# Row-sum reciprocals of a softmax moved from VectorE to GpSimd, as a power of minus one

## The diff under test

The reciprocal of a tile's row sums leaves VectorE's stream, with all its 512 places there. GpSimd takes it at the head of `normalise`, as the row sum to the power of minus one, with a new constant column of -1.0; it waits for ScalarE's exponential, makes the power, waits for its own result, and multiplies. The multiplication, a tensor_tensor with the reciprocal broadcast along the row, becomes a tensor_scalar with the reciprocal as a scalar of each partition.

```diff
-        nhalf = sb("nhalf", [P, NT])
+        nhalf = sb("nhalf", [P, NT + 1])
...
-            def reciprocal(j, i):
-
-                dve.wait_ge(s_exp, pl.since(("s", i), S0))
-                nc.vector.reciprocal(rsm[:, j % 2, i:i + 1], sm[:, j % 2, i:i + 1]).then_inc(s_rec, 1)
-
...
-            nc.vector.memset(nhalf[:, :], -0.5)
+            nc.vector.memset(nhalf[:, 0:NT], -0.5)
+            nc.vector.memset(nhalf[:, NT:NT + 1], -1.0)
...
                 score(2, 0)
                 score(2, 1)
                 if not last:
-                    reciprocal(2, 0)
                     rotate(0, 0)
                     turn(2)
-                    reciprocal(2, 1)
                     score(2, 2)
                     rotate(0, 1)
-                    reciprocal(2, 2)
                     rotate(1, 0)
...
             def normalise(j, i):
                 o, w = i * (i + 1) // 2 * P, (i + 1) * P
+                pool.wait_ge(s_exp, pl.at("s", S0 + 1))
+                nc.gpsimd.tensor_tensor(rsm[:, j % 2, i:i + 1], sm[:, j % 2, i:i + 1], nhalf[:, NT:NT + 1], ALU.pow).then_inc(s_rec, 1)
                 pool.wait_ge(s_rec, pl.at("s", 1))
-                nc.gpsimd.tensor_tensor(pr[:, j % 2, o:o + w], pr[:, j % 2, o:o + w],
-                                        rsm[:, j % 2, i:i + 1].broadcast_to([P, w]), ALU.mult).then_inc(p_norm, 1)
+                nc.gpsimd.tensor_scalar(pr[:, j % 2, o:o + w], pr[:, j % 2, o:o + w], rsm[:, j % 2, i:i + 1], None,
+                                        ALU.mult).then_inc(p_norm, 1)
                 pl.done("score")
```

More of the change, by code:

```diff
@@ L1448, in _ @@
                 score(0, i)
-                if i:
-                    reciprocal(0, i - 1)
-            reciprocal(0, NT - 1)
             def group(g, first, last, more, x_loads=0):
@@ L1464, in group @@
                         score(1, i)
-                        if i:
-                            reciprocal(1, i - 1)
                     rope(3, 0)
-                    reciprocal(1, NT - 1)
                     rope(3, 1)
@@ L1475, in group @@
                     score(1, 1)
-                    reciprocal(1, 0)
                     score(1, 2)
                     turn(2)
-                    reciprocal(1, 1)
                     if last and more:
@@ L1483, in group @@
                         row_stats(1)
-                    reciprocal(1, 2)
                     project(0)
@@ L1492, in group @@
                     turn(3)
-                    reciprocal(1, 3)
                     if last and more:
@@ L1521, in group @@
                     rotate(1, 1)
-                    reciprocal(2, 3)
                     rotate(2, 0)
@@ L1548, in group @@
                 score(3, 1)
-                reciprocal(3, 0)
                 if not last:
                     rotate(3, 0)
-                reciprocal(3, 1)
                 if last and more:
@@ L1558, in group @@
                     rotate(3, 1)
-                reciprocal(3, 2)
                 turn(3)
@@ L1563, in group @@
                     ready(g + 1)
-                reciprocal(3, 3)
                 if not last:
@@ L1582, in group @@
                     rope(1, 0)
-                    reciprocal(0, 0)
                     score(0, 2)
-                    reciprocal(0, 1)
                     rope(1, 1)
                     score(0, 3)
-                    reciprocal(0, 2)
                 else:
@@ L1598, in group @@
                 context(3)
-                if not last:
-                    reciprocal(0, 3)
             def batch(b, more):
```

## What the kernel has to compute

```python
scores = jnp.einsum('bhqd,bhkd->bhqk', q, k) * scale
scores = jnp.where(causal[None, None], jnp.float32(-1000000000.0), scores)
probs = jax.nn.softmax(scores, axis=-1)
ctx = jnp.einsum('bhqk,bhkd->bhqd', probs, values)
ctx = ctx.transpose(0, 2, 1, 3).reshape(b, s, NH * HD)
return ctx @ W_o + b_o
```

## The kernel as it stood

| | before |
|---|---|
| median of 3 runs | 2360.08 us (2357.8 to 2364.37) |
| the profiled execution's own time | 2363.19 us |
| its span | 2361.3 us |
| TensorE matmul busy | 2209.1 us (94%) |
| VectorE busy | 1641.7 us (70%) |
| ScalarE busy | 921.0 us (39%) |
| GpSimd busy | 872.8 us (37%) |
| granted TensorE clock, mean | 0.978 |

### Its profile

One profiled execution on the slowest core, in us unless ns is written; L12 is line 12 of the kernel. 1 busy time (PEld: TensorE's weight loads), 2 busy tenths in 40 slices (PEclk: granted clock), 3 DMA queues, 4 the chain that ended last, 5 costly groups with the idle time before them and its releaser, 6 DMA issues.

```text
span 2361.3 us, 36698 instructions
## 1 busy us (share of the span) xinstructions
PE 2209.1 (94%) x12834; PEld 1868.1 (79%) x12834; DVE 1641.7 (70%) x5531; ACT 921.0 (39%) x2286; POOL 872.8 (37%) x1174
## 2 busy tenths in 40 slices
PE   5879999999999999999999999999999999899987
PEld 1258888888878888788888887788887888788876
DVE  3348776777776776677867777777767778777763
ACT  2225443344533444244434445244442444344441
POOL 2124343344344332443433442443424434444412
PEclk8889999999999999999999999999999999999997
DMA  8961222422233221322233222332222322332212
GB/s 323 376 199 42 76 77 103 141 93 77 84 128 97 83 77 68 123 97 77 83 119 135 77 77 95 117 104 77 77 100 102 99 93 83 143 90 83 82 60 104
DMA packets 80134, 256.26 MB, mean 109 GB/s; under 512 B 10096, under 2 KB 10256, under 8 KB 77904
## 3 DMA queue, kind: packets, MB, share of 16 engines
q1 hardware_dynamic: 76368, 242.00, 29.4%
q0 software_dynamic: 3584, 11.91, 1.4%
HBM read 222.81 MB, written 31.08 MB: 108 GB/s over the span
## 4 chain that ended last, share of the span: by engine, by line
PE 54%; DVE 26%; ACT 11%; DMA 4%; issue 3%; POOL 2%; POOLq 0%; DVEq 0%; SPq 0%
PE mb L483 11%; PE mb L485 11%; PE mb L484 11%; DVE pT L1229 4%; DVE sk L1212 4%; ACT pr L909 3%; PE sk L483 3%; PE sk L484 3%; PE sk L485 3%; DVE nb L1215 3%; PE mb L582 2%; PE mb L555 2%; DMA acc<-in_wmod 2%; PE sk L570 2%; PE sk L571 2%
## 5 line engine op out<-in xcount | busy, mean ns | idle before, releaser
L1689 POOL TENSOR_TENSOR pr<-pr,rsm 128x128 f32<-128x128 f32 (+3 forms) x512 | 371.0, 726 | 1034.4 <-DVE rsm L1223 1032.7
L909 ACT ACTIVATE pr<-sk,nb 128x128 f32<-128x128 f32 (+3 forms) x512 | 270.7, 529 | 491.2 <-DVE nb L1215 488.6
L916 ACT ACTIVATE pT<-mb 128x128 fp32r<-128x128 f32 (+3 forms) x512 | 213.8, 435 | 148.2 <-PE mb L582 138.3
L1229 DVE TENSOR_TENSOR pT<-mb,pT 128x128 fp32r<-128x128 f32 (+3 forms) x512 | 237.5, 483 | 23.9 <-ACT pT L916 18.9
L1212 DVE CUSTOM_DVE_ANT_0 sk<-sk,cst 128x128 f32<-128x128 f32 (+3 forms) x512 | 250.6, 489 | 0.7
L1682 POOL TENSOR_TENSOR rr<-rr 128x256 f32<-128x256 f32 x256 | 192.2, 751 | 139.6 <-DVE rr L1180 136.6
L582 PE MATMUL mb<-cst,pr 128*128 128x128 f32 x1280 | 219.2, 279 | 15.7 <-DVE q L1143 9.5
L876 ACT ACTIVATE qa<-mb,qbg 128x512 fp32r<-128x512 f32 x128 | 87.8, 686 | 343.1 <-PE mb L485 188.6
L483 PE MATMUL mb<-wvo,cxT 128*128 128x512 f32 x512 | 211.6, 413 | 8.7 <-DVE acc L1243 4.8
L485 PE MATMUL mb<-wvo,cxT 128*128 128x512 f32 x512 | 202.3, 395 | 0.0
L484 PE MATMUL mb<-wvo,cxT 128*128 128x512 f32 x512 | 202.1, 395 | 0.0
(11 more groups left out here) (211 smaller groups left out, 5858.9 us busy)
## 6 DMA issues: line engine op xcount, KB each, us to landing
wvo<-wvo_d SPq DMA_DIRECT2D x33, 2048.0 KB, 7.9
wp<-wp_d SPq DMA_DIRECT2D x130, 384.0 KB, 3.1
wr<-wr_d SPq DMA_DIRECT2D x33, 780.0 KB, 4.2
xn<-in_x SPq DMA_DIRECT2D x16, 1024.0 KB, 9.1
pT<-base_d SPq DMA_DIRECT2D x8, 2048.0 KB, 7.5
rr<-in_heads_w SPq DMA_DIRECT2D x16, 576.5 KB, 8.1
cxT<-ff_d SPq DMA_DIRECT2D x8, 1056.0 KB, 10.1
wvo_d<-cxT SPq DMA_DIRECT2D x16, 512.0 KB, 8.4
```

Of the source, the lines that this page charges most:

```text
L909: nc.scalar.activation(pr[:, j % 2, o:o + w], sk[i][:, 0:w], ACT.Exp, bias=nb[:, j % 2, i:i + 1], scale=-1.0, accum_out=sm[:, j % 2, i:i + ...
L916: nc.scalar.activation(pTv[:, HI, 0:i + 1, i * P:(i + 1) * P], mb[pl.slot("m")][:, 0:w].rearrange("p (k n) -> p k n", n=P), ACT.Copy).then ...
L1229: nc.vector.tensor_tensor(pTv[:, LO, at[0], at[1]], mb[pl.slot("m")][:, 0:w].rearrange("p (k n) -> p k n", n=P), pTv[:, HI, at[0], at[1]], ...
L1689: nc.gpsimd.tensor_tensor(pr[:, j % 2, o:o + w], pr[:, j % 2, o:o + w], rsm[:, j % 2, i:i + 1].broadcast_to([P, w]), ALU.mult).then_inc(p_ ...
```

## On the chip

The edit cost 4.8% of the run time.

| | before | after |
|---|---|---|
| median of 4 runs | 2361.4 us | 2475.1 us |
| ratio of after to before | | 1.0485, 95% interval 1.0467 to 1.0504 |
| the profiled execution's own time | 2363.19 us | 2475.63 us |
| its span | 2361.3 us | 2473.8 us |
| TensorE matmul busy | 2209.1 us | 2231.7 us |

What follows compares the result with a forecast made beforehand. TensorE, busy 94% of the span, was taken to bound the kernel. 2360 plus 32 us of waiting for GpSimd less 13 us of VectorE's relief gave about 2379 us, between 2345 and 2412 us.

Steps and rivals of the forecast that it cites:

- Where the loss would appear: Stretch mixing the next head group's eight rotations with two heads' normalisations: GpSimd delays the last rotation, TensorE's transposes wait.
- The cost of a normalisation: On GpSimd, each normalisation costs 0.35 to 0.65 us more, say 0.5 us: the added power less the multiplication's saving.
- The saving: GpSimd's multiplication, reading one tensor instead of two, was put 0.0 to 0.3 us shorter on average; no row timed it.
- How many of them count: First two powers of a stretch fit gaps; four before the last rotation cost 4 x 0.5 less 0.25, 1.75 us.
- The discount from 42 to 32 us: 24 stretches x 1.75 gave 42 us; counted as 32 us because TensorE waited there in only 15 cases.
- VectorE's relief: VectorE delivers earlier without the reciprocal; a third of about 40 us of its waits holding TensorE counted, 13 us gained.
- the case in which only this relief is left: Multiplication 0.6 us shorter pays for the power, GpSimd delays nothing: some 2342 us; chance of any faster result 0.23.

## Review

### Why the prediction had the mechanism but half of its steps mis-sized

**The main cause.** The kernel is 113.7 us slower because TensorE waits 4.4 us for GpSimd's last rotation at the end of a head group, in each of 24 stretches (three in each of eight batches), 24 x 4.36 = 105 us more than before. Two smaller effects nearly cancel: the granted clock falls around the end of that wait, which costs some 40 us (24 x (4.74 - 3.06), the time from the transposes to the next query with the fallen clock and without), and VectorE catches up in the wait, which gives back 34 us (24 x (4.49 - 3.06)). With two normalisations moved behind two rotations on GpSimd, and all work kept, the kernel took 2379.6 us instead of 2475.1 us; with TensorE kept busy in the wait by 16 added matmuls it took 2426.6 us.

**Where the loss would appear: right.** The prediction named the stretch in which rotations and normalisations share GpSimd, and the transposes that wait for the last rotation. The wait of just these transposes for GpSimd went from 20.1 to 124.7 us in the run, and from 1.4 to 106 us in these stretches.

**The cost of a normalisation: the failing term.** The prediction put it at 0.5 us more, from a power of 0.65 us less a saving of 0 to 0.3 us by the multiplication. The power was sized well: 571 ns, and 0.1 us to hand over. The saving had the wrong sign: the per-row scalar made the multiplication longer, from 726 to 1097 ns on average, 0.37 us. The sum is 1.04 us, twice what was said. No row of the profile before showed a tensor_scalar on GpSimd, and the bounds of the estimate left out that it might be slower. That the form matters was measured from both sides: with only the multiplication changed to the per-row scalar, and the reciprocal left on VectorE, the kernel took 2372.6 us against 2360.5 us, and with the power on GpSimd but the multiplication in its broadcast form 2410.8 us against 2475.1 us. The Trainium skill, "GPSIMD Engine Reference", section 3.1, puts an operation with two inputs at more cycles per element than the best of one input. By that the scalar form would be the shorter; here it went the other way, 2.55 ns per column ((1591 - 611) / 384) against 1.70 ns ((1054 - 402) / 384) for the broadcast form.

**How many of them count: too few.** The prediction let two of six powers fit into pauses of GpSimd and counted four, less 0.25 us: 1.75 us per stretch. At their real cost six normalisations add 6.0 us ahead of the last rotation (six powers of 0.67 us and 2.0 us of longer multiplications). The pauses for VectorE's rotary products, 1.0 us per stretch before, are gone, and 4.4 us reached TensorE, in all 24 stretches; the other 0.6 us were not followed. The discount from 42 to 32 us, because only 15 waits showed before, misread those waits: seven of the 15 lie in these stretches, with 1.4 of the 20.1 us. And a stretch without a listed wait had no reserve, as the transposes started about 0.15 us behind the end of the last rotation in all 24.

**The clock: missing from the sum.** TensorE idles for 4.4 us and then runs the next instructions at a lower granted clock, 0.62 on average in the stretch shown; its eight transposes take 1.94 instead of 1.06 us. When the wait was filled with 16 more matmuls, the clock stayed at 1.00 and the kernel became 48.5 us faster. So the clock costs 40 us of the changed kernel's time by the timelines, and 48 us by the device time.

**VectorE's relief: wrong as a gain.** The prediction took 13 us off for the reciprocals that leave VectorE. Without any reciprocal, and with GpSimd's work as before, the kernel took 2368.8 us against 2360.5 us: no gain at all. TensorE waited for the rotated rows 33.3 us instead of 20.1 us and still waited 9.0 us for VectorE behind them. GpSimd paused for VectorE's rotary products 1.8 us per stretch, against 1.0 us before, so taking the reciprocals out did not bring those products sooner; why, stays open. The 81.1 us of the reciprocals' rows were also not what VectorE could gain: its rows overlap, as in the kernel before here, and in the changed kernel its busy time fell by only 35 us.

```profile
1074.10 0.16 DVE L1223 RECIPROCAL rsm<-sm 128x1 f32<-128x1 f32 x1
1074.17 0.41 DVE L1175 TENSOR_TENSOR rr<-mb,cst 128x256 f32<-128x256 f32 x1
```

The prediction's 2342 us for the case in which only this relief is left does not follow from its own 13 us either, which give 2347 us.

**What was given back.** Behind each wait VectorE had less left to work off: from the transposes to the next query it took 4.49 us before, 3.71 us behind waits of about 1.5 us, and 3.06 us behind the filled wait of 4.4 us. This is why the per-row scalar multiplication alone cost 12 us and not the 32 us that its waits add. In the changed kernel the fallen clock took it back: 4.74 us.

### What to carry to other kernels

Average idle time of an engine (GpSimd was at 37%) says nothing about a stretch in which it runs without a pause up to a result that the bounding engine waits for; count what is added ahead of that result, and if it must be there, put it behind: two normalisations moved behind two rotations were worth 95 us here. An estimate for a form of instruction with no row in the profile needs bounds on both sides, a longer one included. And a wait of TensorE can cost less than its length, when another engine catches up in it (1.34 us more of waiting cost 0.56 us here), or more, when the granted clock falls with it (4.36 us more cost 4.61 us), so look at PEclk and at the length of the first instructions behind it.

### What was not expected of the hardware

On GpSimd a float32 multiplication by a per-partition scalar (1591 ns at 128x512) was half as long again as the same one by a broadcast tensor of one column (1054 ns), and it did not matter whether a power ran ahead of it (1578 ns without). Added matmuls made the kernel faster: 16 more of 128x512 in each of 24 waits brought it from 2475.1 to 2426.6 us.
